# Gathers, loads and waits at the opening of a linear-attention stage, moved to their uses

**Trace summary.** How to read it: one execution, slowest core, us unless ns; L and a number is a source line. 1 busy time by engine, 2 the same in 40 slices (tenths; PEclk the granted TensorE clock), 3 DMA queues, 4 the chain that set the end, 5 groups by cost and what they waited for, 6 DMA issues and landing times. The chain is left out here.

```text
span 921.3 us, 15676 instructions
## 1 busy us (share of the span) xinstructions
PE 767.1 (83%) x4746; PEld 616.3 (67%) x4747; DVE 543.3 (59%) x1548; ACT 289.9 (31%) x544; POOL 486.6 (53%) x548
## 2 busy tenths in 40 slices
PE   5899899999999702888888978278999999994856
PEld 5565688888888501666666757256888888883433
DVE  5772584444445606788888765867644444476344
ACT  3170122233222201555555632161232222231000
POOL 4003367777757225455553103017777777777773
PEclk9978999999999955999999985558999999997887
DMA  6994145555546333222222003203555555557334
GB/s 205 395 403 183 46 154 187 183 191 177 197 148 197 120 117 135 65 72 71 69 69 63 2 2 125 92 18 118 167 192 178 197 172 196 178 190 251 92 91 154
DMA packets 44041, 135.00 MB, mean 147 GB/s; under 512 B 9264, under 2 KB 17616, under 8 KB 41936
## 3 DMA queue, kind: packets, MB, share of 16 engines
q1 hardware_dynamic: 22480, 75.53, 21.7%
q0 software_dynamic: 21504, 58.75, 21.1%
HBM read 83.91 MB, written 50.33 MB: 146 GB/s over the span
## 5 line engine op out<-in xcount | busy, mean ns | idle before, releaser
L811 PE MATMUL bank<-w,ext 128*128 x1024 | 245.6, 383 | 5.6 <-DVE ext L592 5.5
L811 PEld LDWEIGHTS bank<-w,ext 128*128 128x128 f32 x1024 | 186.1, 192 | 28.6 <-issue 8.7
L348 POOL DMA_INDIRECT area<-token_table,slots x128 | 122.1, 954 | 156.2 <-DVE slots L560 100.9
L348 POOL DMA_INDIRECT xnT<-token_table,slots x128 | 122.4, 956 | 46.3 <-issue 34.7
L598 DVE TENSOR_TENSOR mids<-mids,bank 128x256 f32<-128x256 f32 x128 | 53.8, 420 | 152.4 <-ACT mids L422 152.4
L366 POOL DMA_INDIRECT back<-slot_table,combine x118 | 121.1, 1026 | 41.4 <-issue 30.5
L831 PE MATMUL bank<-w,mids 128*128 x512 | 132.1, 381 | 1.6 <-DVE mids L605 1.6
L422 ACT ACTIVATE mids<-bank 128x256 f32<-128x256 f32 x128 | 49.0, 383 | 231.5 <-PE bank L811 231.5
L592 DVE COPY ext<-bank 128x512 f32<-128x512 f32 x128 | 88.3, 690 | 40.9 <-PE bank L801 40.4
L175 POOL DMA_INDIRECT back_a<-slot_table,combine x64 | 67.0, 1047 | 56.3 <-DVE x L1213 22.0
L831 PEld LDWEIGHTS bank<-w,mids 128*128 128x128 f32 x512 | 87.5, 191 | 9.3 <-issue 2.8
(11 more groups left out here) (186 smaller groups left out, 1215.7 us busy)
## 6 DMA issues: line engine op xcount, KB each, us to landing
slot_table<-gT SPq DMA_DIRECT2D x32, 512.0 KB, 3.0
slot_table<-ey SPq DMA_DIRECT2D x32, 512.0 KB, 3.0
w<-in_w SPq DMA_DIRECT2D x12, 1024.0 KB, 17.5
token_table<-back SPq DMA_DIRECT2D x8, 512.0 KB, 2.9
turn_a<-in_turn SPq DMA_DIRECT2D x8, 512.0 KB, 3.7
x<-in_x SPq DMA_DIRECT2D x4, 512.0 KB, 6.1
area<-token_table,slots POOLq DMA_INDIRECT x128, 2.9
xnT<-token_table,slots POOLq DMA_INDIRECT x128, 2.8
```

The lines of the kernel that those rows point to most:

```text
L348: pool.indirect_dma_start(out=rows[q % RX][:, a * H:(a + 1) * H], out_offset=None, in_=table, in_offset=bass.IndirectOffsetOnAxis(ap=slots ...
L811: last = nc.tensor.matmul(bH[u % 2][:, a * 2 * I:(a + 1) * 2 * I], xt[u % 2][:, a * H + k * P:a * H + (k + 1) * P], w13[:, bass.ds(expert[ ...
```

**Old kernel.**

- time, median of 3 runs: 921.09 us (919.31 to 922.18)
- profiled execution: time / span: 923.14 us / 921.3 us
- mean granted TensorE clock: 0.903 of full speed
- PE busy: 767.1 us (83% of the span)
- DVE busy: 543.3 us (59%)
- POOL busy: 486.6 us (53%)
- ACT busy: 289.9 us (31%)
- stretch 300 to 321 us: PE busy 16.67 us, clock 1.00
- stretch 321 to 351 us: PE busy 2.07 us, clock 0.51
- stretch 351 to 373 us: PE busy 9.72 us, clock 0.58
- stretch 394 to 545 us: PE busy 131.28 us, clock 1.00

**Task.**

```python
x = x + 0.5 * ffn(layernorm(x))      # 32 experts, 6 per token, and a shared one
x = x + attn(layernorm(x))           # this stage is opened by the change
x = x + 0.5 * ffn(layernorm(x))      # the same weights again

def attn(x):                         # 16 heads of 16, chunks of 128 tokens
    q, k, v = silu(x @ Wq), silu(x @ Wk), x @ Wv
    q, k = rotate(q), rotate(k)
    o = chunked_linear_attention(q, k, v, decay)   # state carried from chunk to chunk
    o = o * sigmoid(x @ Wg1 @ Wg2)
    return (rmsnorm_per_head(o) * norm_weight) @ Wo
```

**Patch.** The gathers of the first two tiles move from the end of GpSimd's program in the expert block to the start of it in the attention block. The loads are issued in another order, `wqkv` first and `wo` with a semaphore of its own; `own` comes ahead of the second `turn` as before, now also ahead of `wo`. The waits for `own`, `wqkv` and `wo`, which stood ahead of all steps, stand at the first use. The product of the two gate weights is made at step -1, in bank `bO` in place of `bQK`. In VectorE's first five steps all root steps of a tile stand ahead of the additions of the next one, and `cosine` and `rotate` among them.

```diff
-                    moe(f, combine, share, gather_rows)
-                    attention(share, back, back_ok, gather_rows)
+                    all_there = moe(f, combine, share)
+                    attention(share, back, back_ok, gather_rows, all_there)
...
-                        if f == 0:
-                            pool.wait_ge(s_there, ST + 4)
-                            for j in range(RB):
-                                gather_rows(j, j % B)
...
                     def _(sp):
+                        def load_turn(n):
+                            sp.dma_start(turn[n % 2][:, :], turn_in[:, n * 4 * H:(n + 1) * 4 * H]).then_inc(turn_ok[n % 2], 16)
+
+                        sp.dma_start(wqkv[:, :], wqkv_in).then_inc(in_ok, 16)
                         for dst, src in ((wg1, wg1_in), (wg2, wg2_in)):
                             sp.dma_start(dst[:, :], src).then_inc(low_ok, 16)
-                        for dst, src in ((wqkv, wqkv_in), (wo, wo_in), (nw, nw_in)):
-                            sp.dma_start(dst[:, :], src).then_inc(in_ok, 16)
-                        for n in range(CH):
-                            if n > 1:
-                                sp.wait_ge(cos_ok, n * B - 2)
-                                sp.wait_ge(swap_ok, n * B - 2)
-                            elif n == 1:
-                                sp.dma_start(own[:, :], const_in[:, OWN:]).then_inc(own_ok, 16)
-                            sp.dma_start(turn[n % 2][:, :], turn_in[:, n * 4 * H:(n + 1) * 4 * H]).then_inc(turn_ok[n % 2], 16)
+                        load_turn(0)
+                        sp.dma_start(own[:, :], const_in[:, OWN:]).then_inc(own_ok, 16)
+                        for dst, src in ((wo, wo_in), (nw, nw_in)):
+                            sp.dma_start(dst[:, :], src).then_inc(wo_ok, 16)
+                        load_turn(1)
+                        for n in range(2, CH):
+                            sp.wait_ge(cos_ok, n * B - 2)
+                            sp.wait_ge(swap_ok, n * B - 2)
+                            load_turn(n)
...
                     def _(pool):
+                        pool.wait_ge(all_there, ST + 4)
+                        for j in range(RB):
+                            gather_rows(j, j % B)
                         for j in STEPS:
...
                         def project_qk(j, b):
-                                pe.wait_ge(wg_ok, 2)
+                                pe.wait_ge(in_ok, 16)
...
                         def gate_out(j, b):
+                            if j == 0:
+                                pe.wait_ge(wg_ok, 2)
...
-                        gate_weights()
-                        pe.wait_ge(own_ok, 16)
-                        pe.wait_ge(in_ok, 48)
                         for j in STEPS:
+                            if j == -1:
+                                gate_weights()
...
-                        act.wait_ge(own_ok, 16)
-                        act.wait_ge(in_ok, 48)
-                        act.wait_ge(wg_ok, 1)
-                        nc.scalar.copy(wg[:, :], bQK[:, :]).then_inc(wg_ok, 1)
...
                         for j in STEPS:
+                            if j == 0:
+                                scaled_weights()
                             at(silu, j + 1)
                             at(norm, j + 2)
                             at(copy_v, j + 1)
+                            if j == -1:
+                                gate_weights()
...
                         last.then_inc(zero_ok, 1)
-                        dve.wait_ge(own_ok, 16)
-                        for j in STEPS:
+                        for j in STEPS[:5]:
+                            for k in range(ROOT):
+                                root_step(k)(j - 1)
+                            at(shifted_mean, j + 3)
+                            at(cosine, j + 1)
+                            for k in range(REST):
+                                at(add_rows(k), j + 4)
+                                if k == 1:
+                                    at(rotate, j + 1)
+                            at(stats, j + 4)
+                            at(moments, j + 4)
+                            at(variance, j + 4)
+                        for j in STEPS[5:]:
                             root_step(0)(j - 1)
                             at(mask_scores(0), j)
...
```

More of the change, by code:

```diff
@@ L178, in gather_rows, with moe @@
                             ).then_inc(back_ok[j % RB], 16)
-                    moe(f, combine, share, gather_rows)
-                    attention(share, back, back_ok, gather_rows)
-                else:
-                    moe(f, combine, share, None)
-        def moe(f, combine, share, gather_rows):
+                    all_there = moe(f, combine, share)
+                    attention(share, back, back_ok, gather_rows, all_there)
+                else:
+                    moe(f, combine, share)
+        def moe(f, combine, share):
             with ExitStack() as mem:
@@ L871, in _, with attention @@
                             results(7)
-        def attention(share, back, back_ok, gather_rows):
+                return s_there
+        def attention(share, back, back_ok, gather_rows, all_there):
             with ExitStack() as mem:
@@ L897, in attention @@
                 turn_ok = [sem(f"turn{b}") for b in range(B)]
-                in_ok, low_ok = sem("in"), sem("low")
+                in_ok, low_ok, wo_ok = sem("in"), sem("low"), sem("wo")
                 zero_ok, own_ok, wg_ok = sem("zero"), sem("own"), sem("wg")
@@ L980, in gate_weights @@
                             for k in range(KC):
-                                last = nc.tensor.matmul(bQK[:, k * H:(k + 1) * H], wg1[:, k * P:(k + 1) * P], wg2[:, :],
+                                last = nc.tensor.matmul(bO[:, k * H:(k + 1) * H], wg1[:, k * P:(k + 1) * P], wg2[:, :],
                                                         start=True, stop=True)
@@ L1071, in update @@
                         def update(j, b):
+                            if j == 0:
+                                pe.wait_ge(own_ok, 16)
                             for c in range(KC):
@@ L1158, in copy_qk @@
                             act.wait_ge(tt_ok, j + 1)
+                            if j == 0:
+                                act.wait_ge(own_ok, 16)
                             if j >= B:
@@ L1183, in spread_roots, with gate_weights, scaled_weights @@
                                            ).then_inc(spread_ok, 1)
-                        act.wait_ge(own_ok, 16)
-                        act.wait_ge(in_ok, 48)
-                        act.wait_ge(wg_ok, 1)
-                        nc.scalar.copy(wg[:, :], bQK[:, :]).then_inc(wg_ok, 1)
[L1189 to L1192, removed]
+                        def gate_weights():
+                            act.wait_ge(wg_ok, 1)
+                            nc.scalar.copy(wg[:, :], bO[:, :]).then_inc(wg_ok, 1)
+                        def scaled_weights():
+                            act.wait_ge(wo_ok, 32)
+                            for k in range(KC):
+                                last = nc.scalar.activation(wo[:, k * H:(k + 1) * H], wo[:, k * H:(k + 1) * H], ACT.Copy,
+                                                            scale=nw[:, k:k + 1])
+                            last.then_inc(wg_ok, 1)
                         for j in STEPS:
+                            if j == 0:
+                                scaled_weights()
                             at(silu, j + 1)
@@ L1272, in stage @@
                                 dve.wait_ge(sp_ok, j * 4 + r + 1)
+                                if j == 0:
+                                    dve.wait_ge(own_ok, 16)
                                 if j >= B:
```

**Outcome.** Faster: a run takes 1.8% less time than it did.

The changed kernel takes 902.51 us, the median of four runs (901.51 to 904.23), beside 920.20 us (918.38 to 922.18) for the kernel before: a ratio of 0.9819, with a 95% interval of 0.9800 to 0.9838, so 15 to 18 us less. Five further runs of the same kernel, in another series, gave 0.9831 (0.9806 to 0.9856).

A forecast was written before the change was run, and what follows sets the result against it. The prediction took the pool's gathers, 1.25 us each, to set the pace of attention's opening: first `swap` 21 us earlier, less 3 us for shared DMA engines and late constants, so 921.1 - 18 = 903 us, range 897 to 911.

The forecast's parts named there:

- The 7.2 us between the last gather and the first load belong to the gathers, and go with them.: Boundary between expert stage and attention: 7.2 us is a tail of the gathers and goes too; otherwise gain about 11 us, 910.
- First addition about 8.5 us after attention begins: Opening of attention, begun at about 322: four gathers take 5.0 us, last lands 2.9 us later, first additions at 330 to 331.
- GpSimd then sets the pace, and the first `swap` comes 21 us sooner, less 3 us for the DMA engines that gathers and loads share.: Attention's opening: sixteen gathers at 1.25 us, 20 us, first `swap` about 342.5, not 363.71; 3 us off for sharing and late constants.
- The wait for the constants `own` no longer in the way of the first addition.: Opening of attention: VectorE's 10.22 us wait for `own` no longer delays its first additions, expected at about 330 to 331 us.
- The root steps ahead of the additions save about 1 us of the first tile's chain, and GpSimd's pace hides it.: First tile in attention: root steps ahead of additions shorten its chain by about 1 us, hidden by the pool's pace.
- Everything after is the same work, shifted.: After attention's opening: the same work, shifted, so 921.1 - 18 = 903 us.
- The loss of 18 us that the prediction feared: Following expert stage: moved low-clock stretches make TensorE lose the 18 us and a little more, 924 us; chance of slower 0.02.

**Why the prediction was right, and where a term was off.**

The main cause of the gain is the boundary between the expert stage and attention. In the kernel before, GpSimd issued eight row gathers at the end of the expert block, 9.7 us long, and 7.17 us passed between the last of them and the first load of attention; all other engines stood still through both. From the last copy of the expert stage to the first load of attention it took 20.53 us before and 3.68 us after: 16.85 us less, where attention with this boundary became 16.49 us shorter. The gathers cost little in their new place, because VectorE waited there in any case: from the first load to its first addition it was 12.50 us before, for the constants `own`, and 12.41 us after, for the gathered rows. With those gathers moved alone, and loads, waits and root steps left as they were, attention became 16.1 us shorter in one trace and 14.8 us in another (237.44 less 221.32 and 222.63), and the kernel took 0.9857 and 0.9864 of the time before; the whole change took 0.9819 and 0.9831.

- **The 7.2 us between the last gather and the first load belong to the gathers, and go with them.** Right. The prediction read this from the other boundary of the kernel, which VectorE crosses in 0.32 us and where no gather was recent. With only four gathers left in the expert block the tail was still 6.85 us; with none there was none, as the first load then came 3.68 us after the last copy, at the moment at which GpSimd, released by SyncE, could start those gathers in the kernel before (3.66 us). So the tail was nearly the same after four gathers and after eight; fewer than four were not tried. What it consists of stays open: a gather lands 2.9 us after its issue in the kernel before, so that the last one had landed some 5 us before the first load.
- **First addition about 8.5 us after attention begins, from four gathers 1.25 us apart of which the last lands in 2.9 us.** Wrong: it took 12.41 us from the first load, and 12.00 us in a second trace of the changed kernel. That it stood at 330.33 us, where 330 to 331 was predicted, is luck: the expert stage of that execution happened to end 3.73 us sooner. The last gather of tile 0 took 7.98 us from its start to the addition that waited for it, because the gathers ran beside the loads. These are 3.4 MB with the second part of the rotation tables (`turn`), and not the 2.8 MB that the prediction counted. With 2.1 MB of the loads held back until tile 0 was there, this was 4.24 us, the first addition stood 8.67 us after the first load, and attention was 3.55 us shorter in the trace, which the times didn't resolve (902.45 us). The Trainium skill, page "DMA: Bandwidth & Descriptors", section "Queues, rings and completion order", says that each DMA engine takes turns, a packet at a time, between the queues that have work for it. The trace agrees: the gather was slowed from 2.9 to at most 8.0 us, yet was there by 330.33 us, while the load of `nw`, issued before it at 320.67 us on SyncE's queue, took 11.6 us and so landed 2 us later.
- **GpSimd then sets the pace, and the first `swap` comes 21 us sooner, less 3 us for the DMA engines that gathers and loads share.** The pace was right, 1.25 us a gather. But GpSimd waited 4.36 us for tile 0's addition (3.97 us in the second trace), so the `swap` came 16.73 us sooner in place of 18. The deduction for the sharing was the term that was mis-sized: 3 us was put for 4.4 us. After its gathers GpSimd waited another 0.90 us for ScalarE, ahead of the `swap`.
- **The wait for the constants `own` no longer in the way of the first addition.** True of the wait, and worth little here. With the gathers left in the expert block, the new loads, waits and root steps made attention 9.28 us shorter in the trace of the fastest run, since the rows were already there and only `own` was missing; the kernel took 915.45 us, 5.9 us less than the kernel before in the same series. With the gathers moved, the rows themselves arrive 12.4 us after the first load, nearly as late as `own` did in the kernel before (12.50 us). The two waits stand side by side, and only the longer one counts: on top of the gathers the rest brought the first addition 2.3 to 2.4 us forward and gave 0.4 to 2.0 us in the traces, with the medians 3.6 us apart when both kernels ran in one series.
- **The root steps ahead of the additions save about 1 us of the first tile's chain, and GpSimd's pace hides it.** The saving was there; that the pace hides it is not shown. From the first addition to the shifted mean it took 6.20 us before (351.00 to 357.20) and 4.95 us after (330.33 to 335.28). In exchange tile 1's additions began 5.03 us after tile 0's in place of 3.68 us. The root steps weren't run by themselves.
- **Everything after is the same work, shifted.** Right: from the start of the second expert stage to the end it is 365.89 us before and 365.91 us after. That the two agree to 0.02 us is chance, as the traces of the other kernels and of a second execution have 366.3 to 367.0 us there. The loss of 18 us that the prediction feared, if the shorter pause moved the stretches of low clock in that stage, didn't come. In steps of 20 us from the stage's start the granted clock was 0.50, 0.59, 0.50, 0.66 and 1.00 before, and 0.50, 0.59, 0.50, 0.65 and 1.00 after.

The predicted 903 us lies 0.5 us from the first measured median and 1.0 us from the second. That closeness owes something to chance: the trace gives 16.5 us for the gain where 18 was forecast, the medians give 17.7 us in one series and 15.2 us in the other, and those of the changed kernel lay 1.5 us apart.

**What to carry to other kernels.**

Gathers issued by GpSimd at the very end of a stage were paid for twice here, by their issue time and by a tail of about 7 us before any engine got into the next stage. Look for such gathers and try them behind the boundary, above all where the next stage opens with a wait that can cover them. Two waits that run side by side must be priced together: the first addition came 14.5 us sooner with the gathers moved, 10.3 us sooner with the loads and waits changed, and 16.9 us sooner with both. When gathers and bulk loads start at the same moment, let the large constants, which were first needed some 30 us later here, follow when the first rows have landed. One trace shows that this brings the rows sooner; the times here don't show that it makes the kernel faster.

**What was not expected of the hardware.**

- The tail after the last gather: 7.17 us after eight gathers (in two kernels), 6.85 us after four, none where the block ended without them. No engine computes in it. VectorE stands idle ahead of attention's first instruction for 5.11 us in the changed kernel and 21.96 us in the one before.
- A gather of 128 rows of 1 KB lands 2.9 us after its issue (the median of the kernel before) and took up to 8.1 us beside 3.4 MB of loads (the longest of a second trace of the changed kernel). The load of `own`, 1,285 KB, took 9.6 us in the kernel before, 10.3 us in the changed one, and 6.5 us when it was issued after tile 0 had landed.
- The same work takes some 4 us more or less from one execution to the next. The last copy of the first expert stage, with the same work before it, started at 314.24 and 316.82 us in two executions of the changed kernel and at 317.97 us in the kernel before; the granted clock of the first 100 us was 0.97, 0.93 and 0.91. A difference of 1 to 3 us is to be read between two marks of the trace, not from the spans.
